# Wider GpSimd weight splits, a reordered tail, and f32 operands in two tail products of an attention and FFN block

### What does this kernel compute?

```python
# 4 sequences of 1024 rows, 128 features; 16 heads of 64; hidden size 384; all f32
def attn(x, wq, wk, wv, wo):
    q, k, v = (jnp.einsum('bsd,hed->bhse', x, w) for w in (wq, wk, wv))
    scores = jnp.einsum('bhse,bhte->bhst', q, k) / 8.0
    weights = softmax(where(causal_mask, -1e9, scores))
    heads = jnp.einsum('bhst,bhte->bhse', weights, v)
    return heads.transpose(0, 2, 1, 3).reshape(b, s, 1024) @ wo.T

def ffn(x, w_gate, w_up, w_down):       # int32 weights times 1/127
    gate, up = einsum(x, w_gate / 127), einsum(x, w_up / 127)
    return einsum(silu(gate) * up, w_down / 127)

x = x + layernorm(attn(layernorm(x)))
x = x + layernorm(ffn(layernorm(x)))
```

### What does the change do?

It has three parts. First, POOL splits the weights of pairs 4 and 5 in one go, and those of 6 and 7, each as 256 columns in an instruction; the items of pairs 5 and 7 go away and those of 4 and 6 stay where they are. Second, in the tail DVE takes its small operations in another order, and the third hidden block of the FFN's m = 0 enters the down product as f32, so that one ACT cast, one POOL subtraction and four f16 matmuls become two f32 matmuls. Third, the last two of the four 128-row blocks of the last pair's outputs are copied by ACT as f32, and two f32 matmuls with the scaled f32 weights take the place of six f16 ones and of a DVE subtraction.

```diff
 POOL_WEIGHTS = {(0, 2): (0, 2), (1, 0): (2, 2)}
-for u in range(3, PAIRS):
+for u in (3, 4, 6):
     for n, w in ((7, 1), (10, 0), (6 if u % 2 else 13, 2)):
         POOL_WEIGHTS[divmod(2 * (u - 3) * NS + n, NS)] = (w, u)
...
+def weights_place(w, u):
+    return POOL_ORDER.index((w, u) if (w, u) in POOL_ORDER else (w, u - 1)) + 1
+
+def weights_until(w, u):
+    return u + (2 if u >= 4 else 1)
...
 LAST_OUT = (misc_items(("o", PAIRS - 1, 0)) + [("yh", PAIRS - 2, HALVES[0])] + misc_items(("o", PAIRS - 1, 1))
             + [("yh", PAIRS - 2, HALVES[1]), ("yl", PAIRS - 2, range(BLOCKS))]
-            + [(part, PAIRS - 1, half) for half in HALVES for part in ("yh", "yl")])
+            + [("yh", PAIRS - 1, HALVES[0]), ("yl", PAIRS - 1, HALVES[0]), ("yf",)])
...
-LOW_ORDER = [i[1:] for i in ITEMS_DVE if i[0] == "misc" and i[1] != "m" and i[1:] not in STAGED]
+WHOLE_OUT = ("o", PAIRS - 1, 1)
+LOW_ORDER = [i[1:] for i in ITEMS_DVE if i[0] == "misc" and i[1] != "m" and i[1:] not in STAGED + [WHOLE_OUT]]
...
+        oT_f = sb("oT_f", [P, TOK], F32)
...
-                                pe.wait_ge(w_lo_done, POOL_ORDER.index((w, pair)) + 1)
+                                pe.wait_ge(w_lo_done, weights_place(w, pair))
...
+            def output_whole():
+
+                n = misc_at(*WHOLE_OUT)
+                pe.wait_ge(misc_hi, n + 1)
+                for c in range(2):
+                    i = 2 + c
+                    last = mm(y_ps[:, i * P:(i + 1) * P], oT_f[:, c * P:(c + 1) * P], w_raw[:, 3, PAIRS - 1, :],
+                              start=False, stop=True, skip_group_check=True)
+                last.then_inc(y_done, 1)
...
-            def down_whole(hb):
-
-                pe.wait_ge(h_done, HB + hb + 1)
+            def down_whole(m, hb):
+
+                pe.wait_ge(h_done, m * HB + hb + 1)
                 pe.wait_ge(f_whole_made, 1)
                 for c in range(2):
-                    last = mm(z_tok(1)[c], h_f[:, 1, hb, c * P:(c + 1) * P], f_whole[:, hb * P:(hb + 1) * P],
+                    last = mm(z_tok(m)[c], h_f[:, m, hb, c * P:(c + 1) * P], f_whole[:, hb * P:(hb + 1) * P],
                               start=(hb == 0), stop=(hb == HB - 1))
...
             down_parts(0)
             down_parts(1)
-            down_whole(0)
-            down_parts(2)
-            down_whole(1)
-            down_whole(2)
+            down_whole(0, 2)
+            down_whole(1, 0)
+            down_whole(1, 1)
+            down_whole(1, 2)
...
+                if (kind, u, half) == WHOLE_OUT:
+                    nc.scalar.copy(oT_f[:, :], misc_bank(n)[:, 0:TOK]).then_inc(misc_hi, 1)
+                    return
...
             h_high(0, 1)
             silu(1, 0)
-            h_high(0, 2)
             silu(1, 1)
...
             y_stats(0)
             y_stats(1)
+            y_moments(0)
+            padded(2, 2, ATT_EPS)
             y_stats(2)
-            y_moments(0)
             y_stats(3)
-            padded(2, 2, ATT_EPS)
             y_moments(1)
             padded(3, 2, ATT_EPS)
             whole_sum(0)
             whole_sum(1)
             sum_stats(0)
             sum_stats(1)
+            sum_moments(0)
             y_left(0)
-            sum_moments(0)
+            padded(4, 2, EPS)
             whole_sum(2)
-            padded(4, 2, EPS)
             whole_sum(3)
             sum_stats(2)
             sum_stats(3)
+            x1_norm(0)
+            x1_norm(1)
+            sum_moments(1)
             y_left(1)
-            sum_moments(1)
-            x1_norm(0)
             padded(5, 2, EPS)
-            x1_norm(1)
+            x1T_low(0)
             x1_norm(2)
-            x1T_low(0)
             x1_norm(3)
...
             def weights(w, u):
...
-                raw, hi, lo = w_raw[:, w, u, :], w_hi[:, w, u, :], w_lo[:, w, u, :]
+                raw, hi, lo = (t[:, w, u:weights_until(w, u), :].rearrange("p u c -> p (u c)") for t in (w_raw, w_hi, w_lo))
                 gp.tensor_scalar(raw, raw, W_SCALE, 0.0, ALU.mult, ALU.add).then_inc(w_scaled, 1)
...
             h_low(0)
             h_low(1)
-            h_low(2)
```

More of the change, by code:

```diff
@@ L840, in _ @@
                     output_low(*item[1:])
+                elif item[0] == "yf":
+                    output_whole()
             def x1_transposes(m):
@@ L871, in down_parts @@
                 for c in range(2):
[L872 to L875, removed]
-            def down_whole(hb):
-                pe.wait_ge(h_done, HB + hb + 1)
+                    mm(z_tok(0)[c], h_lo[:, 0, hb, c * P:(c + 1) * P], fT[:, 2, hb * P:(hb + 1) * P], start=False, stop=False)
+            def down_whole(m, hb):
+                pe.wait_ge(h_done, m * HB + hb + 1)
                 pe.wait_ge(f_whole_made, 1)
                 for c in range(2):
-                    last = mm(z_tok(1)[c], h_f[:, 1, hb, c * P:(c + 1) * P], f_whole[:, hb * P:(hb + 1) * P],
+                    last = mm(z_tok(m)[c], h_f[:, m, hb, c * P:(c + 1) * P], f_whole[:, hb * P:(hb + 1) * P],
                               start=(hb == 0), stop=(hb == HB - 1))
-                    if hb == HB - 1:
+                    if hb == HB - 1 and (m == 1 or c == 1):
                         last.then_inc(z_ready, 1)
```

### What did one profiled run look like?

One profiled execution on the slowest core, in us unless ns is written; L12 is line 12 of the kernel. 1 busy time (PEld: TensorE's weight loads), 2 busy tenths in 40 slices (PEclk: granted clock), 3 DMA queues, 4 the chain that ended last, 5 costly groups with the idle time before them and its releaser, 6 DMA issues.

```text
span 151.4 us, 5321 instructions; the slowest of 8 cores (150.5 to 151.4 us)
## 1 busy us (share of the span) xinstructions
PE 141.4 (93%) x1971; PEld 105.5 (70%) x1971; DVE 128.4 (85%) x336; ACT 121.6 (80%) x263; POOL 117.5 (78%) x177
## 2 busy tenths in 40 slices
PE   6999878899999999999999999999999999999970
PEld 2344357478768886888688778777897788963660
DVE  2988998998989898989898988988899867788683
ACT  3158789888989988997999799969997999750680
POOL 0568998899969999999999999999898873005251
PEclk9999999999999999999999999999999999999999
DMA  4899966699848760973295039404930000000001
GB/s 128 182 197 181 215 133 148 154 208 237 208 116 187 183 176 15 208 163 76 48 215 127 0 87 212 93 0 102 210 80 2 4 4 0 4 0 0 4 0 69
DMA packets 12857, 16.56 MB, mean 109 GB/s; under 512 B 1760, under 2 KB 8416, under 8 KB 12832
## 3 DMA queue, kind: packets, MB, share of 16 engines
q1 hardware_dynamic: 12688, 16.16, 47.5%
q10 hardware_dynamic: 144, 0.07, 0.2%
HBM read 5.60 MB, written 0.26 MB: 39 GB/s over the span
## 4 chain that ended last, share of the span: by engine, by line
PE 50%; POOL 18%; DVE 10%; ACT 8%; issue 6%; DMA 5%; POOLq 1%; DVEq 0%; ACTq 0%
POOL p_lo L1358 13%; PE st_ps L729 6%; PE st_ps L731 4%; PE s_ps L701 4%; PE o_ps L761 4%; PE o_ps L765 4%; PE o_ps L762 4%; DMA qs_all<-qs_all 3%; ACT p_f L957 3%; PE s_ps L703 3%; PE misc_ps L585 2%; ACT p_hi L960 2%; DMA x_sb<-xk 2%; PE misc_ps L601 2%; PE misc_ps L598 2%
## 5 line engine op out<-in xcount | busy, mean ns | idle before, releaser
L1358 POOL TENSOR_TENSOR p_lo<-p_f,p_hi 128x448 f16<-128x448 f32 (+1 forms) x73 | 76.0, 1066 | 6.3 <-ACT p_hi L960 6.1
L1114 DVE TENSOR_REDUCE part_max<-s_ps 128x1 f32<-128x512 f32 (+1 forms) x80 | 53.8, 684 | 1.9 <-PE s_ps L703 0.8
L957 ACT ACTIVATE p_f<-st_ps 128x448 f32<-128x448 f32 (+1 forms) x80 | 46.4, 580 | 7.5 <-PE st_ps L732 7.0
L960 ACT ACTIVATE p_hi<-st_ps 128x448 f16<-128x448 f32 (+1 forms) x80 | 46.7, 583 | 0.0
L729 PE MATMUL st_ps<-qs_all,ks_all 128*128 128x512 f16 (+7 forms) x128 | 32.9, 285 | 0.6 <-ACT p_hi L960 0.2
L761 PE MATMUL o_ps<-v_ext,p_hi 128*128 128x65 f16 x300 | 32.9, 192 | 0.2 <-POOL p_lo L1358 0.2
L762 PE MATMUL o_ps<-v_ext,p_hi 128*128 128x64 f16 x300 | 33.0, 193 | 0.0
L765 PE MATMUL o_ps<-v_ext,p_lo 128*128 128x65 f16 x300 | 29.9, 194 | 0.0
L761 PEld LDWEIGHTS o_ps<-v_ext,p_hi 128*128 128x128 f16 x300 | 27.8, 98 | 2.1 <-POOL p_lo L1358 0.4
L731 PE MATMUL st_ps<-qs_all,ks_all 65*128 65x448 f16 (+6 forms) x112 | 29.1, 273 | 0.0
L762 PEld LDWEIGHTS o_ps<-v_ext,p_hi 128*128 128x128 f16 x300 | 26.1, 97 | 2.3
(11 more groups left out here) (213 smaller groups left out, 322.0 us busy)
## 6 DMA issues: line engine op xcount, KB each, us to landing
ks_all<-k_hi SPq DMA_DIRECT2D x14, 256.0 KB, 3.2
qs_all<-q_hi SPq DMA_DIRECT2D x14, 192.0 KB, 3.3
ks_all<-k_lo SPq DMA_DIRECT2D x14, 128.0 KB, 3.1
qs_all<-aux_q SPq DMA_DIRECT2D x3, 384.0 KB, 5.7
qs_all<-q_hi SPq DMA_DIRECT2D x14, 64.0 KB, 2.9
qs_all<-q_lo SPq DMA_DIRECT2D x14, 64.0 KB, 2.4
ks_all<-aux_k SPq DMA_DIRECT2D x3, 256.0 KB, 7.2
x_sb<-xk SPq DMA_DIRECT2D x2, 256.0 KB, 3.4
```

What stands on the lines that cost most here:

```text
L957: nc.scalar.activation(p_f[:, j, 0:SLOT_WIDTH[j]], scored, ACT.Exp)
L960: nc.scalar.activation(slot_part(p_hi, h, j), scored, ACT.Exp).then_inc(exp_done, 1)
L1114: nc.vector.tensor_reduce(part_max[:, h % 2, cols], s_ps[:, n % 2, 0:len(parts) * keys].rearrange("p (i k) -> p i k", k=keys), AX_X, ALU.m ...
L1358: gp.tensor_tensor(slot_part(p_lo, h, j), p_f[:, j, 0:SLOT_WIDTH[j]], slot_part(p_hi, h, j), ALU.subtract).then_inc(lo_done["pool"], 1)
```

### What were the times without the change?

| | us |
|---|---|
| median of 3 runs | 154.28 (154.15 to 154.37) |
| the profiled execution | 153.47 |
| its span, first to last instruction, slowest core | 151.4 |
| spans of the 8 cores | 150.5 to 151.4 |
| PE, DVE, ACT, POOL busy | 141.4, 128.4, 121.6, 117.5 |
| POOL busy in each 10 us from 50 to 110 | 9.70, 9.55, 9.70, 9.64, 9.47, 9.56 |
| PE busy in the same stretches | 10.00, 10.00, 10.00, 10.00, 9.79, 10.00 |
| ACT busy in the same stretches | 8.90, 9.58, 8.89, 9.01, 9.80, 8.81 |
| POOL: the split of wq for pair 5, that of wq for pair 7 (20 slots later) start | 66.89, 97.20 |
| tail: last matmul into y starts, PE's 22 filler matmuls end | 134.69, 139.72 |
| tail: the first transposes of x1n start | 139.79 and 140.12 |
| tail: DVE's last x1n ends, the last two statistics of z start | 141.66, 146.59 |

### What happened to the run time?

Run time stayed within half a per cent, down by 0.29%.

The kernel after took 153.94 us (median of 18 runs) against 154.17 us before on the same chip; the ratio is 0.9971, with a 95% interval from 0.9958 to 0.9984. That is 0.45 us faster on 154.2 us, between 0.25 and 0.65 us. (The ratio leaves disturbed executions out; the plain medians are 0.23 us apart.)

What follows compares the result with a forecast made beforehand. The prediction took GpSimd to bound the kernel from about 68 to 96 us. 154.28 us before, less 1.0 in the heads and 0.0 in the tail, gave 153.3 us, range 152.3 to 154.4.

Steps and rivals of the forecast that it cites:

- a gain of 1.0 us in the heads: In the heads: half of the at most 2.0 us returns, as ScalarE and VectorE are about 90% busy: -1.0 us.
- From about 68 to 96 us GpSimd bounds the kernel: In the heads: half of the chain from 60 to 98 us is GpSimd's p_lo subtractions, with its weight splits between them.
- The price of a merge: GpSimd's weight splits: one of 256 columns instead of two of 128 saves 2 x 1.12 - 1.58 = 0.66 us.
- The 4.0 us taken off GpSimd: Six merges: 2.0 us in pairs 6 and 7, inside the bound stretch, and 2.0 in pairs 4 and 5, ahead of it.
- The most that could come back: Four heads between GpSimd's weight items at 66.9 and 97.2 us: at most 4 x (7.6 - 7.1) = 2.0 us.
- the estimated 7.1: Time per head in us where TensorE paces the chain: 6.9 us from step to step, 7.1 with the value projections.
- the tail returns nothing: After the heads: the f32 products and new DVE order gain nothing; the down product's part is 0.0, within 0.3 us.
- y was expected at the same time: Last outputs: two f32 matmuls take 0.50 us, the f16 ones about 0.45 with their wait; y unchanged within 0.1 us.
- The first x1n was expected 0.5 us earlier: In the tail: the new DVE order makes the first x1n some 0.5 us earlier.
- 22 fillers: In the tail: 22 filler matmuls hold TensorE till 139.7 us, despite the earlier first x1n.
- an early first half would buy next to nothing: In the tail: despite an earlier first x1n, the last x1n, behind its power, stays near 141.6 us.
- 0.26 us more of TensorE's time: Down product: f32 costs TensorE 0.50 - 0.24 = 0.26 us more, about repaid by earlier statistics of m = 0.

### Why was the prediction right in direction and range, and where its sum was wrong?

The main cause of the measured outcome: the merged weight splits took away the one wait of TensorE for GpSimd, 0.38 us near slot 50 (a slot is a fifth of a head, counted from the first exponential), and nothing else in the heads; the tail gave 0.16 us of it back. With the merged splits alone the trace from slot 15 to the end was 0.38 us shorter, with the whole change 0.25 us.

- The forecast was 153.3 us, from a gain of 1.0 us in the heads and none in the tail, with a range of 152.3 to 154.4 us. 153.94 us lies in the range and the kernel is faster, but the gain of 0.45 us (0.25 to 0.65) is less than half of what was forecast. The range reached up to 154.4 us, where nothing is gained, so that the time lies in it says little for the mechanism.
- "From about 68 to 96 us GpSimd bounds the kernel" is the step that failed. The chain of waits named GpSimd for that whole stretch because it had no idle time and because TensorE waited for it at the stretch's end, at 96.39 us. A chain that is followed back from such a wait stays on an engine that never paused, whoever set the pace of the others. The rest of the profile spoke against it: TensorE waited for GpSimd a single time between 46 and 108 us, 0.2 us in its own row, while ScalarE waited for TensorE six times, 4.8 us. A run that took 22.9 us of the p_lo work (the low halves of the probabilities) off GpSimd and left the splits as they were shows it outright: the last exponential came 0.36 us earlier, not several us.
- The price of a merge, 2 x 1.12 - 1.58 = 0.66 us, was right: a split of 256 columns took 1.59 us after the change. The 4.0 us taken off GpSimd turned into idle time, 4.2 us of waits instead of 0.7 between 46 and 108 us.
- The most that could come back was put at 4 x (7.6 - 7.1) = 2.0 us. Here 7.6 us a head was GpSimd's own pace between two of its weight items, taken for the kernel's. The kernel's pace was that of the exponentials: (50.00 - 6.40) / 6 = 7.27 us a head from slot 20 to slot 50, before and after the change alike. GpSimd was slower than that, so it fell behind, by (97.20 - 66.89) - 4 x 7.27 = 1.2 us between these two items, and the head or so that lies between a p_lo and its use took the lag up but for the last 0.38 us. That TensorE sets the 7.27 us, near the estimated 7.1, is what the waits point to; no run here lightened TensorE.
- That the tail returns nothing, 0.0 within 0.3 us, held as a sum (it lost 0.16 us) and missed in its terms. y was expected at the same time within 0.1 us: its first statistics start 0.11 us later, because two f32 matmuls take TensorE 0.50 us, while the six f16 matmuls took 0.39 us with their wait for VectorE's subtraction, which is only 0.05 us of it; the prediction had put them at 0.45 us. The Trainium skill, in FP8 and Floating Point Precision, section TensorE Precision Notes, states that true f32 takes four passes through the array. The trace bears that out: f32 matmuls of 128 columns in a row start 0.22 us apart, f16 ones 0.056 us; the first f32 one behind an f16 one took 0.05 us more, which makes 0.50 us for two.
- The first x1n was expected 0.5 us earlier and held up by 22 fillers to 139.7 us. With both f32 products undone it came 0.22 us earlier, with the full change 0.11 us. And the fillers did not hold the transposes up: these start 0.40 us behind the start of the first x1n in the kernel before and in the kernel after, at 140.23 us after the change. That is ahead of the fillers' modelled end, 135.47 + 4.91 = 140.38 us, as a filler lasts 0.38 us to its modelled end but the next one starts after 0.22 us. The last filler starts at 140.00 us, so by this estimate TensorE was free at 140.22 us, just in time: an x1n still earlier would have been held up, as the prediction had it.
- That an early first half would buy next to nothing was right, but less for the fillers than for VectorE's order: it normalises the first half ahead of the second half's moments. With the f32 products undone the power for the second half starts 0.32 us later than before (10.12 against 9.80 us behind the last exponential), the last x1n ends nearly where it did (11.53 against 11.56 us), and the tail is 0.07 us shorter. In the full change the 0.11 us by which y is later comes on top: 10.23 and 11.64 us.
- In the down product 0.26 us more of TensorE's time was to be repaid by the earlier statistics of m = 0. TensorE's extra time was 0.17 us (2.00 against 1.83 us for the same products), and the statistics of m = 0 start 0.18 us earlier than in the kernel before. Against a kernel that differs in this product alone, the price was 0.12 us, 0.04 ahead of the last power and 0.08 in it: most of the 0.17 us passed while VectorE was still busy with m = 0.

What stays open: the times give 0.25 to 0.65 us of gain, the traces 0.25. Ahead of slot 15 the cores differ by over a microsecond with nothing changed there, so a part of the measured 0.45 us may be scatter of the start; no run here tells. The merged splits alone, 0.38 us by the trace, measured 0.9993 (0.9966 to 1.0020) by the slowest core, which holds both 0.38 us and nothing; by the average span of the eight cores they measured 0.33 us, with an estimated 0.09 us either way, as the trace has it. The parts of the tail, 0.07 to 0.12 us, rest on one trace of each kernel, whose cores agree on them.

The Trainium skill, in Perfetto Trace Analysis, section Identifying the Most-Contended Engine, takes the engine of highest occupancy as the most contended one, to be optimised first, and warns that matmul busy time is a bad measure of TensorE's headroom. Here, matmul time aside, GpSimd was the busiest engine from 50 to 110 us, with 57.6 of the 60 us against 55.0 for ScalarE and 52.8 for VectorE, and 22.9 us less work on it returned 0.38 us in the heads. The measurement decides: occupancy named an engine that ran late but, that one wait aside, held nobody up, and the waits named TensorE.

### What carries over to other kernels?

Before pricing relief of an engine that a chain of waits names, look up how often and how long anyone waits for it: a chain stays on an engine without pauses all the way back from a single wait, and that wait was all that was to be had here. Take the pace from the steady starts of an instruction that every engine must keep up with (here the exponentials), not from the items of the engine under suspicion. A subtraction saved on VectorE is worth only the gap that it leaves on TensorE, here 0.05 us, and an f32 matmul in place of two or three f16 ones has to be paid from that.

### What was not expected of the hardware?

From slot 15 to the last exponential, 87 us of work, the eight cores of a kernel agree to 0.01 to 0.2 us, and the medians of the six kernels with relieved GpSimd to 0.04 us (86.77 to 86.81), so that traces resolve 0.05 us where 10 to 18 timed runs leave 0.2 to 0.4 us of uncertainty either way. The last power on GpSimd, two columns of f32, took 0.78 us instead of 0.70 in both kernels in which the f32 down product stood, on all of their cores, and 0.70 us in all other kernels (on one core of one of them 0.86 us). Where it took 0.78 us it started 0.13 us behind the first of VectorE's two result instructions, elsewhere 0.04 us. What lengthens it was not tried.
